# The last attention head: denominators in two parts, values quad by quad, and one more quad summed on TensorE

**Profiler page.** The page is one execution under the profiler, slowest core; times in us unless marked ns, Lnnn a source line. Parts: engine busy times, 40 slices in busy tenths (PEclk is TensorE's granted clock), DMA queues, the critical chain, the costliest instruction groups (busy, mean ns, idle before and its releaser), DMA issues.

```text
span 1377.8 us, 19834 instructions
## 1 busy us (share of the span) xinstructions
PE 1352.5 (98%) x7388; PEld 901.5 (65%) x7388; DVE 872.4 (63%) x1361; ACT 702.4 (51%) x1276; POOL 821.6 (60%) x304
## 2 busy tenths in 40 slices
PE   9999999999989999999999999999999998989999
PEld 7778888888865555555555555555555544678787
DVE  5333433334368888878788887878888721568562
ACT  4222222223236767667676766667676775342420
POOL 4000000000009999999999999999999996362361
PEclk9999999999999999999999999999999999899999
DMA  6596666666747988988898898889889776430130
GB/s 235 160 293 191 209 194 206 196 204 198 233 145 177 221 198 198 210 191 199 195 221 201 191 218 189 198 196 217 202 193 215 154 171 155 150 122 2 35 119 30
DMA packets 114012, 248.99 MB, mean 181 GB/s; under 512 B 18558, under 2 KB 51626, under 8 KB 98571
## 3 DMA queue, kind: packets, MB, share of 16 engines
q1 hardware_dynamic: 102699, 166.12, 40.3%
q0 software_dynamic: 11232, 81.79, 29.3%
HBM read 103.64 MB, written 55.73 MB: 116 GB/s over the span
## 4 chain that ended last, share of the span: by engine, by line
PE 63%; DVE 3%; DMA 2%; ACT 2%; issue 1%; POOL 0%; SPq 0%; DVEq 0%; POOLq 0%
PE bank L773 18%; PE bank L786 16%; PE bank L758 16%; PE bank L1350 7%; DMA pool_sum<-inverses 1%; PE bank L853 1%; PE bank L813 1%; PE bank L809 1%; DVE o_part L1539 1%; ACT prob L1009 1%; PE bank L1217 1%; DVE rec L1562 0%; ACT keys L1385 0%; PE bank L1287 0%; DMA w_raw<-in_aWo 0%
## 5 line engine op out<-in xcount | busy, mean ns | idle before, releaser
L973 POOL TENSOR_TENSOR pool_sum<-prob,pool_sum 128x2048 f32<-128x2048 f32 x141 | 673.5, 4777 | 71.4 <-PE bank L786 62.2
L903 DVE TENSOR_REDUCE parts<-bank 128x1 f32<-128x512 f32 x952 | 580.7, 681 | 132.9 <-PE bank L758 131.3
L1009 ACT ACTIVATE prob<-bank 128x512 f32<-128x512 f32 x896 | 455.1, 613 | 151.5 <-PE bank L773 150.0
L773 PE MATMUL bank<-qs,keys 97*128 97x512 f32 x1024 | 415.2, 412 | 3.9 <-PEq L88 2.4
L758 PE MATMUL bank<-keys,qs 96*128 96x512 f32 x952 | 379.2, 398 | 0.0
L773 PEld LDWEIGHTS bank<-qs,keys 97*128 97x128 f32 x1024 | 193.1, 189 | 155.1 <-issue 92.0
L786 PE MATMUL bank<-prob,vh 128*32 128x512 f32 x1792 | 213.6, 600 | 0.0
L758 PEld LDWEIGHTS bank<-keys,qs 96*128 96x128 f32 x952 | 181.6, 191 | 38.6 <-issue 4.9
L246 POOL TENSOR_TENSOR o_part<-o_part 128x512 fp32r<-128x512 f32 x4 | 5.0, 1287 | 323.7 <-ACT bo_high L307 323.7
L266 ACT ACTIVATE khi<-bank,bk_sb 128x512 fp32r<-128x512 f32 x64 | 43.8, 690 | 213.3 <-PE bank L421 211.6
L336 DVE SCALAR_TENSOR_TENSOR klo<-bank,bk_sb,khi 128x512 fp32r<-128x512 f32 x64 | 47.7, 750 | 116.6 <-ACT khi L266 116.6
(11 more groups left out here) (209 smaller groups left out, 1293.1 us busy)
## 6 DMA issues: line engine op xcount, KB each, us to landing
dma_sum<-prob POOLq DMA_DIRECT2D x78, 1024.0 KB, 9.6
keys<-keys_high SPq DMA_DIRECT2D x112, 256.0 KB, 4.8
keys_high<-khi SPq DMA_DIRECT2D x16, 1024.0 KB, 4.4
keys_low<-klo SPq DMA_DIRECT2D x16, 1024.0 KB, 7.9
values<-o_part SPq DMA_DIRECT2D x16, 1024.0 KB, 8.8
vh<-values SPq DMA_DIRECT2D x32, 512.0 KB, 7.6
o_part<-in_ctxT SPq DMA_DIRECT2D x15, 1024.0 KB, 10.7
keys<-keys_low SPq DMA_DIRECT2D x56, 256.0 KB, 4.6
```

The lines of the kernel that those rows point to most:

```text
L773: pe.matmul(score_bank(h, k)[:, :], keys[0:KM, u, k * P:(k + 1) * P], qs[0:KM, h % 3, :], start=True, stop=True).then_inc(score_ready, 1)
L903: dve.tensor_reduce(parts[:, n % C, n // C:n // C + 1], pass1[n % UNIT_BANKS][:, :], AX.X, ALU.max).then_inc(part_done, 1)
L973: pool.tensor_tensor(total, four(h, q), total, ALU.add).then_inc(pool_added, 1)
L1009: act.activation(one(h, k), score_bank(h, k)[:, :], ACT.Exp, scale=1.0 / math.sqrt(HD)).then_inc(exp_done, 1)
```

**Starting point.**

| what | value |
|---|---|
| median of 3 runs | 1375.28 us (1374.86 to 1379.35) |
| the profiled execution, its own time | 1379.66 us |
| its span in the trace | 1377.8 us |
| TensorE busy | 1352.5 us, 98% of the span |
| VectorE / ScalarE / GpSimd busy | 872.4 / 702.4 / 821.6 us |
| chain that ended last: TensorE | 63% of the span |
| same chain: DMA `pool_sum<-inverses` | 1% of the span |
| 1117.40 to 1159.80 us (last head's scores) | TensorE busy 42.05 of 42.40 us, clock 1.00 |
| 1159.80 to 1172.90 us (up to the projection) | TensorE busy 9.86 of 13.10 us, clock 0.87 |
| 1172.90 to 1192.00 us (projection and on) | TensorE busy 19.10 of 19.10 us, clock 0.85 |

**Computes.**

```python
# S = 512 queries, 8192 keys, 16 heads of 32 columns, float32 throughout
scores = jnp.einsum('bhqd,bhkd->bhqk', q, k) / jnp.sqrt(jnp.asarray(HEAD_DIM, q.dtype))
attn = jax.nn.softmax(scores, axis=-1)
out = jnp.einsum('bhqk,bhkd->bhqd', attn, v)
out = out.transpose(0, 2, 1, 3).reshape(B, S, D_MODEL)
return out @ Wo + bo
...
x = x + cross_attention(layernorm(x), ctx, ctx)     # the part above
x = x + linear_attention(layernorm(x))
x = x + mixture_of_experts(layernorm(x))
```

**Change tried.** The inverses of heads 0 to 13 are made in the first steps of the last head, in a free half of the value tile, before that half is loaded for the last head; the biases are loaded after the output weights instead of before them. Behind the store of head 14's denominators SyncE issues the spreading of the first three groups, and then the trip of head 14's four rows. The pieces of `spread` are placed so that the first three don't touch the 512 columns which that store reads. Quad 9 of the last head goes from the accumulating DMA to TensorE. Values of the last head come one quad at a time, and two output sums stand inside the score loop, at steps 51 and 59 (one at 53 before).

```diff
--- before.py
+++ after.py
@@ -38,9 +38,9 @@
 BURSTS = {12: (0, 1), 21: (2, 3), 30: (4, 5, 6), 40: (7, 8), 49: (9, 10), 58: (11, 12, 13)}
 TAIL_AT, TAIL = 3, (14, 15)
 DEN_AT = 30
-LAST_BURSTS = {13: (0, 1), 21: (2, 3), 29: (4, 5), 37: (6, 7), 45: (8, 9), 53: (10, 11), 61: (12, 13)}
+LAST_BURSTS = {4 * q + 9: (q,) for q in range(QUADS - 2)}
 LAST_TAIL_AT, LAST_DEN_AT = 5, 37
-OUT_SUMS = {53: 0}
+OUT_SUMS = {51: 0, 59: 1}
 UNITS = C * (KEYS // 512)
 PARTS = UNITS + 1
 BANKS, UNIT_BANKS = 3, 4
@@ -49,7 +49,7 @@
 
 
 OWNER = "DBBDBBDBBDBBDBBD"
-LAST_OWNER = "DBBDBBDBPDBPBPPP"
+LAST_OWNER = "DBBDBBDBPPBPBPPP"
 
 
 class Chain:
@@ -584,13 +584,18 @@
 
         LAST = H - 1
         w_hi, w_lo, a_hi, a_lo = (quarter(keys, 0, c) for c in range(LOADS))
-        ROWS = LAST * C
+        FIRST_ROWS, LAST_ROWS = (LAST - 1) * C, C
         KW = 3 * HD + 1
         w15_lo, w15_hi = qs[:, 1, :], qs[:, 2, :]
         a15_hi, a15_lo = qs[:, 0, 0:P], qs[:, 0, P:2 * P]
         den4 = dma_sum[:, 0, 0:S].rearrange("p (j n) -> p j n", j=4)
         den_sum, den_inv, a15, rec15 = (dma_sum[:, 0, S + j * P:S + (j + 1) * P] for j in range(4))
-        spread = pool_sum[:, 0, :].rearrange("p (g n) -> p g n", g=C)
+        den_first = vh[:, KT // 2:, :].rearrange("p k d -> p (k d)")
+        first4 = den_first[:, 0:S].rearrange("p (j n) -> p j n", j=4)
+        first_sum, first_inv = den_first[:, S:S + P], den_first[:, S + P:S + 2 * P]
+
+
+        spread = [pool_sum[:, 0, (g + 1) % C * S:((g + 1) % C + 1) * S] for g in range(C)]
         bias, bias15 = parts[:, 0, 0:C], parts[:, 1, C - 1:C]
 
         wo_in, bias_in = sem("wo_in"), sem("bias_in_last")
@@ -691,6 +696,8 @@
                 sp.wait_ge(den_evac, h + 1)
                 sp.dma_start(den_d[:, h, :], pool_sum[0:P:HD, h % 2, 0:S]).then_inc(den_stored[h % 2], 16)
 
+            sums_v = den_d.rearrange("j h (t n) -> (h t) j n", t=C)
+            inv_v = inv_d.rearrange("h (t n) -> (h t) n", t=C)
             load_v(0, 0)
             load_v(0, 1)
             for h in range(H):
@@ -714,11 +721,14 @@
                     if h and c == STORE_AT:
                         store_den(h - 1)
                 sp.wait_ge(pv_done, QUADS * (h + 1))
+                if h == LAST - 1:
+                    sp.wait_ge(den_stored[0], 8 * (H - 2))
+                    sp.wait_ge(den_stored[1], 8 * (H - 2))
+                    sp.dma_start(first4[0:FIRST_ROWS, :, :], sums_v[0:FIRST_ROWS, :, :]).then_inc(den_in, 16)
+                    sp.wait_ge(inv_ready, 1)
+                    sp.dma_start(inv_v[0:FIRST_ROWS, :], first_inv[0:FIRST_ROWS, :]).then_inc(inv_stored, 16)
+                    sp.wait_ge(inv_stored, 16)
                 load_v(h + 1, 1)
-
-            sp.dma_start(bias, ins["bias_cols"][:, 0, :]).then_inc(bias_in, 16)
-            for t in range(C):
-                sp.dma_start(parts[t * HD:(t + 1) * HD, 1, 0:C], ins["bias_cols"][P - HD:P, 0, :]).then_inc(bias_in, 16)
             sp.wait_ge(score_ready, KT * LAST)
             for d, to, to15 in zip(wo_d, (w_hi, w_lo), (w15_hi, w15_lo)):
                 n = (C - 1) * P
@@ -727,16 +737,25 @@
                 sp.dma_start(to[KW - 1:KW, C - 1, :].bitcast(F32), d[D:D + 1, :]).then_inc(wo_in, 16)
                 for t in range(C):
                     sp.dma_start(to15[t * HD:(t + 1) * HD, :].bitcast(F32), d[D - HD:D, :]).then_inc(wo_in, 16)
+
+
+            sp.dma_start(bias, ins["bias_cols"][:, 0, :]).then_inc(bias_in, 16)
+            for t in range(C):
+                sp.dma_start(parts[t * HD:(t + 1) * HD, 1, 0:C], ins["bias_cols"][P - HD:P, 0, :]).then_inc(bias_in, 16)
+
+            def load_spread(g):
+                m = 4 if g < C - 1 else 3
+                sp.dma_start(spread[g][0:m * HD, :], inv_d[4 * g:4 * g + m, :].unsqueeze(1).to_broadcast([m, HD, S])).then_inc(spread_in[g], 16)
+
             store_den(LAST - 1)
+            for g in range(C - 1):
+                load_spread(g)
             sp.wait_ge(den_stored[0], 8 * H)
-            sp.wait_ge(den_stored[1], 8 * H - 16)
-            sp.dma_start(den4[0:ROWS, :, :], den_d.rearrange("j h (t n) -> (h t) j n", t=C)[0:ROWS, :, :]).then_inc(den_in, 16)
-            sp.wait_ge(inv_ready, 1)
-            sp.dma_start(inv_d.rearrange("h (t n) -> (h t) n", t=C)[0:ROWS, :], den_inv[0:ROWS, :]).then_inc(inv_stored, 16)
-            sp.wait_ge(inv_stored, 16)
-            for g in range(C):
-                m = 4 if g < C - 1 else 3
-                sp.dma_start(spread[0:m * HD, g, :], inv_d[4 * g:4 * g + m, :].unsqueeze(1).to_broadcast([m, HD, S])).then_inc(spread_in[g], 16)
+            sp.dma_start(den4[0:LAST_ROWS, :, :], sums_v[FIRST_ROWS:FIRST_ROWS + LAST_ROWS, :, :]).then_inc(den_in, 16)
+            sp.wait_ge(inv_ready, 2)
+            sp.dma_start(inv_v[FIRST_ROWS:FIRST_ROWS + LAST_ROWS, :], den_inv[0:LAST_ROWS, :]).then_inc(inv_stored, 16)
+            sp.wait_ge(inv_stored, 32)
+            load_spread(C - 1)
 
         @block.tensor
         def _(pe):
@@ -876,7 +895,6 @@
                         values(h, LAST_BURSTS[k])
                     if h == LAST and k in OUT_SUMS:
                         out_sums(OUT_SUMS[k])
-            out_sums(1)
             values(LAST, TAIL)
             out_sums(2)
             last_denominators()
@@ -914,22 +932,25 @@
                         unit(to, n)
 
             link = Chain(dve, last_vec)
+            dve.wait_ge(den_in, 16)
+            link(dve.tensor_reduce(first_sum[0:FIRST_ROWS, :], first4[0:FIRST_ROWS].rearrange("p j n -> p n j"), AX.X, ALU.add))
+            dve.reciprocal(first_inv[0:FIRST_ROWS, :], first_sum[0:FIRST_ROWS, :]).then_inc(inv_ready, 1)
             dve.wait_ge(den_done, LAST)
             dve.memset(a_lo[KW - 1:KW, C - 1, :].bitcast(F32), 0.0).then_inc(row_zero, 1)
-            dve.wait_ge(den_in, 16)
-            link(dve.tensor_reduce(den_sum[0:ROWS, :], den4[0:ROWS].rearrange("p j n -> p n j"), AX.X, ALU.add))
-            dve.reciprocal(den_inv[0:ROWS, :], den_sum[0:ROWS, :]).then_inc(inv_ready, 1)
+            dve.wait_ge(den_in, 32)
+            link(dve.tensor_reduce(den_sum[0:LAST_ROWS, :], den4[0:LAST_ROWS].rearrange("p j n -> p n j"), AX.X, ALU.add))
+            dve.reciprocal(den_inv[0:LAST_ROWS, :], den_sum[0:LAST_ROWS, :]).then_inc(inv_ready, 1)
 
             def divided(g):
                 r = rows_of(g)
                 dve.wait_ge(spread_in[g], 16)
                 dve.wait_ge(o_sum, g + 1)
-                dve.tensor_tensor(spread[r, g, :], sum_bank[r, :], spread[r, g, :], ALU.mult).then_inc(att_mul, 1)
+                dve.tensor_tensor(spread[g][r, :], sum_bank[r, :], spread[g][r, :], ALU.mult).then_inc(att_mul, 1)
 
             def low_part(g):
                 r = rows_of(g)
                 dve.wait_ge(att_hi, g + 1)
-                dve.scalar_tensor_tensor(a_lo[r, g, :], spread[r, g, :], bias[r, g:g + 1], a_hi[r, g, :].bitcast(F32),
+                dve.scalar_tensor_tensor(a_lo[r, g, :], spread[g][r, :], bias[r, g:g + 1], a_hi[r, g, :].bitcast(F32),
                                          ALU.add, ALU.subtract).then_inc(att_lo, 1)
 
             dve.wait_ge(bias_in, 16 * (1 + C))
@@ -1021,7 +1042,7 @@
                 act.wait_ge(att_mul, g + 1)
                 if g == 0:
                     act.wait_ge(bias_in, 16 * (1 + C))
-                act.activation(a_hi[r, g, :], spread[r, g, :], ACT.Identity, bias=bias[r, g:g + 1]).then_inc(att_hi, 1)
+                act.activation(a_hi[r, g, :], spread[g][r, :], ACT.Identity, bias=bias[r, g:g + 1]).then_inc(att_hi, 1)
 
             for h in range(H):
                 for k in range(KT):
```

**Forecast.** TensorE sets the last head's time; removing waits and half-clock work, less quad 9's 1.1 us, would end 4.5 us earlier, at 1371. Late rows instead start the projection near 1178.5, not 1173, about 5 us later: 1379 us expected, range 1369 to 1384.

**Effect.** Run time went up by 0.68%.

The changed kernel takes 1386.71 us (median of 5 runs, 1384.78 to 1388.16), the one before 1375.28 us in the same comparison (median of 5 runs, 1372.69 to 1379.35). The ratio of the two is estimated at 1.0068, with a 95% interval of 1.0048 to 1.0088: slower, by about 9 us. The medians alone lie 11.4 us apart. The profiled execution took 1387.07 us, its span is 1385.3 us (before: 1379.66 and 1377.8 us); the profiled execution of the kernel before took longer than any of its five, and the two traces lie only 7.5 us apart. All ratios are of fast runs; one execution of a kernel of the experiments (the second output sum behind the loop) took 2210.79 us at a mean granted clock of 0.555 and is left out of its ratio.

What follows compares the result with a forecast made beforehand.

Steps and rivals of the forecast that it cites:

- The late rows near 1162, the division near 1165.5.: Last head: head 14's four-row read lands with the third spread near 1162; VectorE waits for it before its first division, near 1165.5.
- Some 13 us of work behind the division.: TensorE from step 59: four scores, last values and sums still to do, some 12 us, 13 with half clock.
- Quad by quad gains and loses about the same.: Last head's values taken one quad at a time: no net gain or loss; quad 9's row sums counted separately, 1.1 us added.
- A queue served in order.: DMA queue: spreads landed 6.9, 14.2 and 16.9 us after issue, one behind the other; the late four-row read lands with the third.
- The strongest way to the other side: Small late read passes on other DMA engines, lands near 1153, nothing stalls: 1371 us; faster by over 0.3% was given 0.33.

**Why the prediction was wrong.**

**The main cause, outright.** VectorE runs its list in program order, and the list has the sum and inverse of head 14's four rows of denominators ahead of the first division, which is of heads 0 to 3 and doesn't use them. Those rows landed at 1165.28, so the division came at 1167.19 and TensorE, which needs it in the middle of the last scores, stood still for 10.03 us (2.56 us before the change). With the two first divisions alone moved ahead of the late rows, everything else as changed, the ratio to the kernel before fell from 1.0068 to 1.0009 and the wait to 3.36 us. The place of the wait is the second part: with the second output sum alone put back behind the score loop the ratio was 1.0032, and the stretch from division to projection 10.19 us in place of 14.95 us.

**The mechanism was forecast, and its size was too small.** The forecast had the late rows behind the spreads (the reads that bring the inverses to all rows) in the queue, the division behind the rows, TensorE waiting for it at step 59 (the second output sum), and the projection at 1178.5, for a time of 1379 us with 1384 at most. The projection came at 1182.14, 3.6 us later than that, and the time was 1386.71 us, outside the range. Two terms were mis-sized:

- *The late rows near 1162, the division near 1165.5.* They came at 1165.28 and 1167.19. The term that failed is SyncE's arrival at the last store and the spreads, forecast near 1145.5. The early trip (read, inverse and store for heads 0 to 13) was given the 8.4 us that such a trip took before; it took 13.6 us of SyncE's time (its read 4.6 us in place of 2.05, its store 6.85 us in place of 4.28). The weights were issued faster behind it and gave part of that back, so SyncE reached the last store at 1147.76 and the first spread at 1148.35. From there to the late rows it was 16.9 us, as forecast. That is in part luck: the same 16.9 us came about with other neighbours, an accumulating DMA beside the spreads before and the weights ahead of them now. The last store took 10.05 us, where it had taken 4.91 us, but this need not have cost anything: the rows' read stood behind the spreads, and with the read issued 6.7 us sooner, at 1151.17, the rows still landed only at 1161.99. From the rows to the division the forecast had over 3 us, without saying from what; it was 1.9 us, which hid part of the miss and left 1.7 us for the division.
- *Some 13 us of work behind the division.* It was 14.95 us. Work that had run at full clock came after an idle stretch: the output sum took 1.93 us where 1.07 us is usual, and the granted clock was 0.85 between 1167.86 and 1182.10, a mixture of the two levels of 1.2 and 2.4 GHz; it had been 1.00 up to 1157.83 and was 0.50 from 1164 to 1166, while the engine stood idle. TensorE also waited 0.94 us there for the last exponentials.

**How much of the miss these terms are.** The forecast counted 5.5 us up to the projection and took 3.7 us of it to the end; the traces have 9.15 us up to the projection and 7.5 us at the end. The two terms are thus 3.6 us of the 7.7 us between 1379 and 1386.71 us, and alone they would have given about 1382.6 us, inside the range. Nearly all of the rest is that the medians lie 11.4 us apart and the two traces 7.5 us; the profiled execution of the kernel before took 1379.66 us, 4.4 us above its median. No stage of a trace shows that part, and its cause stays open.

**"Quad by quad gains and loses about the same."** Smaller bursts and quad 9 on TensorE together, put on the kernel before with nothing else, gave 0.9972, about 4 us, where the forecast had nothing for the bursts, 1.1 us of cost for quad 9, and about 1 us gained with the second wait. That wait did go. The traces point to the accumulating DMA of quad 9, which no longer ran beside the spreads; bursts and quad 9 weren't run apart, so which of them gave it isn't shown.

**A queue served in order.** This step held. The late rows' read took 1.6 us with nothing ahead and 7.4 us behind three spreads. Between 1157.83 and 1165.28, with hardly anything else moving, the DMA engines were 23% busy, which is 3.7 of 16 (the last two figures of the row are this share and GB/s); from 1158 to 1164, while the spreads moved at 99 GB/s, it was 26%, or 4.2:

```profile
1157.83:1165.28 7.45, 0.01 (x1) 0.00 (x0) 0.00 (x0) 0.90 (x2) 0.50 (x1) 0.77 0.23 87
```

The Trainium skill, page "DMA: Bandwidth & Descriptors", section "Why a DMA increments its semaphore by 16 and not by 1", says that a transfer is split over the largest number of engines up to 16 that divides the outermost dimension of both its sides, and that SyncE's transfers take the lowest-numbered ones. By that rule a spread of four rows and the read of four rows share the same four engines; the 3.7 to 4.2 engines of this trace agree with the number, and which four they are no trace here shows.

**The strongest way to the other side**, that the small read of the late rows passes on engines of its own and the time is 1371 us, did not happen. Nor is SyncE's late arrival at the last store the deciding cost: with the early trip out of its way it issued that store at 1141.96, and the kernel still took 1385.07 us (1.0063), as the inverses' store waited 8.2 us and the late rows 10.8 us in the queue. The spreads went out no sooner there, so what an earlier issue of them would give is open.

**What stays open.** The kernel with the first divisions moved ahead still takes 4 to 5 us more than the kernel before with only the smaller bursts and quad 9 moved (1378.99 and 1374.72 us on the same chip). By the traces the difference is the wait inside the loop (14.67 us from division to projection against 10.43 us); the kernel with both mended, the order and the place of the wait, was not run. How much of the store's 10 us is due to the weights and how much to the accumulating DMA wasn't taken apart.

**What to carry to other kernels.**

When part of a chain is split off as "late", look at every in-order list it stands in, the engine's and the DMA queue's, and give them the same order. Here the queue had the spreads first and VectorE the late rows first, at 1.0068; with the spreads' divisions first on VectorE too it was 1.0009, and with the late rows first in the queue too it was 1.0028. A wait moved into a loop costs its length, and also the work behind it that used to run inside it. Don't size a transfer by its old landing time if the change moves it into a busier stretch: here a store of 8 KB went from 4.9 to 10 us, and the early trip from 8.4 to 13.6 us.

**What the runs showed of the hardware.**

Small additions on VectorE beside GpSimd's: three of 56x128 took 4.6 to 5.4 us each while GpSimd ran additions of about 4.9 us, and the same sums as one reduction took 1.09 us beside the same GpSimd work. The Trainium skill, page "SBUF — State Buffer", section "SBUF: two separate sides", says that a VectorE instruction with two inputs in SBUF and a GpSimd instruction that reads SBUF take a shared port pair as an exclusive lock for their whole length; the durations agree with it.

The three spreads, 256 KB each, moved at about 100 GB/s once alone, with about four engines' worth of busy time, while the core's DMA engines together moved 232 GB/s in the stretch before.
